# Final stage of a two-layer MoE kernel: residual of all 16 tiles into PSUM ahead of the expert rows, and the rows read back in eight transfers

**Profile.** One profiled execution on the slowest core, in us unless ns is written; L12 is line 12 of the kernel. 1 busy time (PEld: TensorE's weight loads), 2 busy tenths in 40 slices (PEclk: granted clock), 3 DMA queues, 4 the chain that ended last, 5 costly groups with the idle time before them and its releaser, 6 DMA issues.

```text
span 818.1 us, 13820 instructions
## 1 busy us (share of the span) xinstructions
PE 682.1 (83%) x4513; PEld 510.5 (62%) x4513; DVE 514.6 (63%) x1202; ACT 443.3 (54%) x929; POOL 491.7 (60%) x734
## 2 busy tenths in 40 slices
PE   6178889698888997787998988997986777999967
PEld 3166556465467886665665655664655656889956
DVE  2666676576465445376666756685746575899925
ACT  3346765565663653626777656554654432666514
POOL 5948787777757776955538457466467640355520
PEclk9599999899999998899999989998999697999989
DMA  5695483553270001263636635785455410344463
GB/s 169 195 281 135 122 196 90 138 141 77 78 124 8 1 1 64 90 118 113 176 87 174 170 72 142 183 184 149 126 177 150 121 52 27 104 150 157 143 225 116
DMA packets 55885, 102.82 MB, mean 126 GB/s; under 512 B 9796, under 2 KB 23880, under 8 KB 54696
## 3 DMA queue, kind: packets, MB, share of 16 engines
q1 hardware_dynamic: 42928, 73.09, 35.1%
q0 software_dynamic: 8416, 23.30, 10.0%
q10 hardware_dynamic: 4472, 5.54, 2.1%
HBM read 49.60 MB, written 45.01 MB: 116 GB/s over the span
## 4 chain that ended last, share of the span: by engine, by line
PE 49%; POOL 18%; DVE 12%; issue 10%; ACT 7%; DMA 4%; ACTq 1%; SPq 0%; POOLq 0%; DVEq 0%
PE ps L2121 5%; PE ps L2078 5%; PE ps L2518 5%; PE ps L2104 4%; PE ps L1953 4%; POOL prob L862 3%; PE ps L1974 3%; POOL fT L912 3%; PE ps L2535 3%; DVE negmax L1545 3%; PE ps L2245 3%; POOL rstd L846 2%; DVE den L1553 2%; PE ps L2228 2%; PE ps L2100 2%
## 5 line engine op out<-in xcount | busy, mean ns | idle before, releaser
L1545 DVE TENSOR_REDUCE negmax<-ps 128x2 fp32r<-128x512 f32 (+4 forms) x304 | 186.5, 625 | 116.7 <-PE ps L2078 113.4
L2078 PE MATMUL ps<-kT,qT 127*128 127x192 f32 (+5 forms) x512 | 159.7, 381 | 0.0
L1201 ACT ACTIVATE prob<-ps 128x512 f32<-128x512 f32 (+1 forms) x192 | 94.6, 524 | 68.9 <-PE ps L2104 67.6
L862 POOL TENSOR_SCALAR_AFFINE_SELECT prob<-prob 128x512 f32<-128x512 f32 (+1 forms) x192 | 112.7, 614 | 0.0
L2078 PEld LDWEIGHTS ps<-kT,qT 127*128 127x128 f32 (+1 forms) x512 | 98.5, 206 | 2.7
L1054 POOL DMA_INDIRECT token_y<-ys_sb,y_row x47 | 45.0, 958 | 71.7 <-DVE ys_sb L1908 71.1
L1197 ACT ACTIVATE prob<-ps 128x384 f32<-128x384 f32 (+1 forms) x128 | 65.2, 548 | 40.1 <-PE ps L2100 39.2
L2121 PE MATMUL ps<-prob,v_aug 128*32 128x256 f32 (+4 forms) x1024 | 79.7, 420 | 5.1 <-POOL prob L862 3.5
L2104 PE MATMUL ps<-qT,kT 128*128 128x512 f32 (+3 forms) x256 | 76.1, 355 | 7.0 <-ACT prob L1201 6.8
L857 POOL TENSOR_TENSOR carry_p<-neg_half 128x1 f32<-128x1 f32 x80 | 16.3, 204 | 92.1 <-ACT prob L1201 73.9
L2071 PE MATMUL ps<-band,ident_b 128*128 128x384 bf16 (+1 forms) x128 | 48.5, 379 | 25.8 <-DMA kT<-stack_k 19.0
(11 more groups left out here) (241 smaller groups left out, 1608.3 us busy)
## 6 DMA issues: line engine op xcount, KB each, us to landing
stack_q<-hi_sb SPq DMA_DIRECT2D x16, 512.0 KB, 2.9
turned_o<-oT SPq DMA_DIRECT2D x32, 256.0 KB, 2.1
stack_k<-hi_sb SPq DMA_DIRECT2D x12, 512.0 KB, 3.6
qT<-stack_q SPq DMA_DIRECT2D x16, 384.0 KB, 4.7
qT<-stack_q SPq DMA_DIRECT2D x32, 192.0 KB, 4.6
kT<-stack_k SPq DMA_DIRECT2D x32, 192.0 KB, 5.0
xs_sb<-slot_x SPq DMA_DIRECT2D x47, 129.0 KB, 2.1
w_sb<-in_w POOLq DMA_DIRECT2D x16, 352.0 KB, 3.4
```

The costliest lines, as they stand in the source:

```text
L862: ins = pool.affine_select(out=sel, in_=sel, compare_op=ALU.is_ge, fill=0.0, base=base, pattern=[[0, GH], [sign, hi_q - lo_q]], channel_mu ...
L1201: act.activation(prob1[:, part % PROB_BUFS, i % GH, 0:cols], ps[:, bank, 0:cols], ACT.Exp, scale=SCALE).then_inc(exped[1].sem, 1)
L1545: dve.tensor_reduce(out=negmax[:, g % 2, t, j * m:(j + 1) * m], in_=ps[:, k % 2, 0:m * n].rearrange("p (h n) -> p h n", n=n), axis=AX.X, o ...
L2078: ins = pe.matmul(dst[:, jj, :], qT[l][r][0:RAW_ROWS[l], k if l == 0 else k % 2, t * P:(t + 1) * P], kT0[r][0:RAW_ROWS[0], k0:k0 + n] if l ...
```

**Timings so far.**

| | before |
|---|---|
| median of 3 runs | 820.29 us (817.08 to 820.93) |
| time of the profiled execution | 820.18 us |
| its span | 818.1 us |
| TensorE matmul busy | 682.1 us (83%) |
| VectorE busy | 514.6 us (63%) |
| ScalarE busy | 443.3 us (54%) |
| GpSimd busy | 491.7 us (60%) |
| mean granted TensorE clock | 0.93 of full speed |

**Reference program.**

```
x = _layernorm(x + _L0_attn_ref(x, ...)); x = _layernorm(x + _L0_ffn_ref(x, ...))
x = _layernorm(x + _L1_attn_ref(x, ...)); x = _layernorm(x + _L1_ffn_ref(x, ...))

# in _L1_ffn_ref
topv, topi = jax.lax.top_k(sigmoid(x @ gate_w.T), 2); topv = topv / topv.sum(-1)
dw[t, topi[t]] = topv[t]
y = _mlp(x, sw1, sw2, sw3)                       # shared
for e in range(16): y = y + _mlp(x, w1[e], w2[e], w3[e]) * dw[:, e:e+1]

def _layernorm(x, eps=1e-5):                     # over the 256 channels
    return (x - mean(x)) / sqrt(var(x) + eps)
```

**Change tried.** The residual products of all 16 tiles come ahead of the wait for the rows, as eight products of 512 columns: each bank now holds a pair of tiles in its two halves, and no bank is used twice. The rows are read in eight transfers of two tiles (512 KB each), four issued by SyncE and four by ScalarE, and TensorE waits for them by pairs. VectorE starts the statistics of a pair only when both of its tiles are summed, where before it started a tile's when that tile was.

```diff
@@ -558,7 +558,7 @@
 
         dst_put = signal("dst_put")
         diag_put = signal("diag_put")
-        back_in = [signal(f"back_in{g}") for g in range(B)]
+        back_in = [signal(f"back_in{g}") for g in range(TT // 2)]
         y_step = signal("y_step")
         y_sum, y_var, y_rstd, y_shift, y_norm, y_out = (signal(n) for n in ("y_sum", "y_var", "y_rstd", "y_shift", "y_norm", "y_out"))
         y_root = signal("y_root")
@@ -692,8 +692,8 @@
             y_rows = ys_dram[0:2 * TOK, :].rearrange("(t p k) c -> p t k c", p=P, k=2)
             for r in range(4):
                 sp.wait_ge(ys_kept[r].sem, 16 * len(range(r, NS, 4)))
-            for g in range(0, B, 2):
-                sp.dma_start(back[:, g * NT:(g + 1) * NT, :, :], y_rows[:, g * NT:(g + 1) * NT, :, :]).then_inc(back_in[g].sem, 16)
+            for g in range(0, TT // 2, 2):
+                sp.dma_start(back[:, 2 * g:2 * g + 2, :, :], y_rows[:, 2 * g:2 * g + 2, :, :]).then_inc(back_in[g].sem, 16)
             for g in range(2 * B):
                 sp.wait_ge(y_norm.sem, 2 * g + 2)
                 rows = out[g // 2].rearrange("(t p) c -> p t c", p=P)[:, g % 2 * 2:g % 2 * 2 + 2, :]
@@ -1485,8 +1485,8 @@
             y_rows = ys_dram[0:2 * TOK, :].rearrange("(t p k) c -> p t k c", p=P, k=2)
             for r in range(4):
                 act.wait_ge(ys_kept[r].sem, 16 * len(range(r, NS, 4)))
-            for g in range(1, B, 2):
-                act.dma_start(back[:, g * NT:(g + 1) * NT, :, :], y_rows[:, g * NT:(g + 1) * NT, :, :]).then_inc(back_in[g].sem, 16)
+            for g in range(1, TT // 2, 2):
+                act.dma_start(back[:, 2 * g:2 * g + 2, :, :], y_rows[:, 2 * g:2 * g + 2, :, :]).then_inc(back_in[g].sem, 16)
             load_table(3, ACT.Sqrt)
 
             def root(pair):
@@ -1498,7 +1498,7 @@
                 if t % 2 == 0 and t + 2 < TT:
                     root(t // 2 + 1)
                 act.wait_ge(y_shift.sem, t // 2 + 1)
-                act.activation(y_all[:, t, :], ps[:, t % 8, 0:C], ACT.Identity, bias=shift2[:, t:t + 1],
+                act.activation(y_all[:, t, :], ps[:, t // 2, t % 2 * C:(t % 2 + 1) * C], ACT.Identity, bias=shift2[:, t:t + 1],
                                scale=rstd2[:, t:t + 1]).then_inc(y_norm.sem, 1)
 
 
@@ -1912,8 +1912,8 @@
             for pair in range(TT // 2):
                 t = 2 * pair
                 for n in (t, t + 1):
-                    dve.wait_ge(y_sum.sem, n + 1)
-                    dve.bn_stats(out=stats2[:, n, :], in_=ps[:, n % 8, 0:C]).then_inc(y_step.sem, 1)
+                    dve.wait_ge(y_sum.sem, t + 2)
+                    dve.bn_stats(out=stats2[:, n, :], in_=ps[:, pair, n % 2 * C:(n % 2 + 1) * C]).then_inc(y_step.sem, 1)
                 for n in (t, t + 1):
                     dve.wait_ge(y_step.sem, 4 * pair + 1 + n - t)
                     dve.bn_aggr(out=mv2[:, n, :], in_=stats2[:, n, :]).then_inc(y_step.sem, 1)
@@ -2545,16 +2545,15 @@
 
             pe.wait_ge(diag_put.sem, 2 * TT)
             pe.wait_ge(e_y.sem, NS)
-            for t in range(8):
-                pe.matmul(ps[:, t, 0:C], ident[:], y_all[:, t, :], start=True, stop=False)
+            for pair in range(TT // 2):
+                pe.matmul(ps[:, pair, :].rearrange("p (t c) -> p t c", c=C), ident[:], y_all[:, 2 * pair:2 * pair + 2, :],
+                          start=True, stop=False, skip_group_check=True)
             for t in range(TT):
-                if t >= 8:
-                    pe.wait_ge(y_norm.sem, t - 7)
-                    pe.matmul(ps[:, t % 8, 0:C], ident[:], y_all[:, t, :], start=True, stop=False)
-                if t % NT == 0:
-                    pe.wait_ge(back_in[t // NT].sem, 16)
-                pe.matmul(ps[:, t % 8, 0:C], diag_w[:, t, 0, :], back[:, t, 0, :], start=False, stop=False)
-                pe.matmul(ps[:, t % 8, 0:C], diag_w[:, t, 1, :], back[:, t, 1, :], start=False, stop=True).then_inc(y_sum.sem, 1)
+                if t % 2 == 0:
+                    pe.wait_ge(back_in[t // 2].sem, 16)
+                dst = ps[:, t // 2, t % 2 * C:(t % 2 + 1) * C]
+                pe.matmul(dst, diag_w[:, t, 0, :], back[:, t, 0, :], start=False, stop=False, skip_group_check=True)
+                pe.matmul(dst, diag_w[:, t, 1, :], back[:, t, 1, :], start=False, stop=True, skip_group_check=True).then_inc(y_sum.sem, 1)
 
 
 MADE_IDENT, MADE_EARLY, MADE = 4, 24, 38
```

**After the run.** The kernel now needs 0.97% less time.

The changed kernel takes 810.21 us (median of 5 runs, 809.78 to 813.72) against 820.29 us before in the same comparison (5 runs, 817.08 to 823.41). The ratio is 0.9903, with a 95% interval of 0.9875 to 0.993: faster by 5.7 to 10.3 us. Single executions of either kernel spread over 4 to 6 us, so the medians alone (10.1 us apart) say less than the ratio (8.0 us). The execution that was profiled is the slowest of the five, 813.72 us.

A forecast was written before the change was run, and what follows sets the result against it. The prediction took the tail as bound by the DMA until the first rows land, then by TensorE: 7.5 us gained there, less 0.4 us of drain, net some 7.1 us from 820.29 us; forecast 813.4 us, range 811.0 to 816.4 us.

The forecast's parts named there:

- What bounds the tail: Last 25 us: the end is set first by the DMA bringing the rows back, until 793.36 us, then by TensorE.
- Products out of the stretch, 3.4 us: TensorE's stretch of 40 products: the 8 late residual ones, 3.4 us at full clock, leave it.
- The first pair lands some 2.7 us sooner: Reads of the rows: 1 MB moves ahead of the first landing instead of 2 MB, so it comes near 790.6 us.
- The clock lost after the idle wait, 1.8 us: TensorE's 19.0 us stretch: 1.8 us was clock lost after the idle wait, and should go too.
- The residual work sets the start of the rows' products, 2.3 us sooner: Ahead of the rows: sixteen tiles' residual work ends near 791.1 us, partly at half clock; TensorE then starts on rows.
- The drain, 0.4 us longer: After the last product: both statistics of the last pair run there, giving back about 0.4 us; the other 5.7 us stays.
- The sum: Tail: 7.5 us gained by TensorE ending at 804.9 instead of 812.4 us, less 0.4 us, net some 7.1 us.
- half clock for the whole stretch on rows: Strongest way to the other side: TensorE's products on rows take 27.6 us instead of 13.8 us, time about 827 us.
- the transfers progress together and the first pair lands no sooner: Milder miss, in the reads of the rows: some 4 to 5 us of gain would be left.
- VectorE set the pace: Milder miss, in the stretch on rows: VectorE, now starting by pairs, sets the pace; no size given.

**Why the prediction was right, and where it missed.**

**The main cause.** The kernel is faster because the stretch between the issue of the reads of the expert rows and the end fell from 32.6 to 25.0 us. Three terms make that up: the rows land sooner, TensorE has less work behind them, and it doesn't lose its clock while it waits. Kernels with a part of the change, or with products of zeros that keep TensorE busy while it waits, set them apart. Times are of one profiled execution each, in us; the drain is the time from the end of the last product on. The last column is how much faster the whole kernel was than the kernel before timed beside it, by the ratio, with its 95% interval:

| kernel | issue to first product | products on rows | drain | issue to end | whole kernel faster by |
|---|---|---|---|---|---|
| before | 7.89 | 19.01 | 5.73 | 32.63 | |
| before, TensorE kept busy by zero products | 7.94 | 17.53 | 5.76 | 31.23 | 2.5 (0.6 to 4.4) |
| the same with eight transfers | 4.88 | 17.53 | 5.75 | 28.16 | 6.0 (3.7 to 8.2) |
| residual ahead, four transfers, zero products | 7.96 | 14.05 | 6.09 | 28.10 | 6.3 (4.0 to 8.6) |
| the whole change | 4.84 | 14.07 | 6.09 | 25.00 | 8.0 (5.7 to 10.3) |
| the whole change, second time | 5.47 | 13.97 | 6.02 | 25.46 | 6.1 (4.2 to 7.9) |
| eight transfers alone | 4.92 | 20.57 | 5.70 | 31.19 | 2.1 (0.1 to 4.2) |
| residual ahead alone | 7.84 | 15.76 | 6.05 | 29.65 | 2.0 (-0.7 to 4.7) |

With the clock kept, eight transfers are worth 3.1 us and the residual ahead 3.1 us (3.5 us of TensorE's work less 0.33 us of drain), and they add: 31.23 - 3.07 - 3.13 = 25.03 us against 25.00 us measured. The remaining 1.4 us is the clock: the whole change leaves TensorE idle only 0.92 us ahead of the rows, so it keeps 2.4 GHz, where it fell to half in the kernel before. Without zero products the eight transfers alone gained 1.4 us and the residual alone 3.0 us, 4.4 us together against 7.6 us for both at once, because each alone leaves an idle wait (4.41 and 3.90 us) behind which the first products on rows ran at 0.50 (1.2 GHz).

That the terms add so closely is shown by these single profiles and not by the times of whole kernels. All the gains from issue to end lie inside the intervals of the last column, but the intervals are too wide to tell either half with the clock kept (6.0 and 6.3 us) from the whole change (8.0 and 6.1 us).

- **What bounds the tail** (the DMA until the first row, then TensorE): right. After the change TensorE is busy 5.00 of 5 us and VectorE waits 0.28 us for it ahead of nearly every pair.
- **Products out of the stretch, 3.4 us:** right. 40 products take 17.53 us and 32 take 14.05 us at full clock, 3.5 us apart.
- **The first pair lands some 2.7 us sooner, as 1 MB moves ahead of it and not 2 MB:** right, 3.05 us, at the same 410 GB/s. At that rate 1 MB (1.05 million bytes) takes 2.6 us; no run shows where the other 0.5 us comes from. The Trainium skill, "DMA: Bandwidth & Descriptors", section "Queues, rings and completion order", says that on each DMA engine descriptors are consumed in ring order; by that rule an early small transfer isn't held up by those queued behind it, and the trace agrees with its first landing at 4.80 us where it was 7.85 us.
- **The clock lost after the idle wait, 1.8 us:** the mechanism was right, the term was too large. Keeping TensorE busy in the kernel before recovered 1.5 us of the 19.01 us. The forecast counted 40 products at full clock as 40 x 0.43 = 17.2 us, where they measure 17.53 us: half of the difference is that the last product lasts 0.59 us and not the 0.43 us at which they follow each other. The Trainium skill, "TensorE: Matmul & The Clock Gate", section "HAM oscillation — how this bites in real kernels", describes the pattern: TensorE waits for a DMA between two bursts of matmuls, and the next burst starts at the lower clock. The traces agree: 0.50 behind waits of 3.9 to 5.7 us, 1.00 behind 0.92, 1.34 and 2.68 us. The wait of 3.90 us followed a burst of 7.10 us, so a long burst ahead of the wait didn't prevent it.
- **The residual work sets the start of the rows' products, 2.3 us sooner:** this step missed in the first profile. The forecast took over the half-clock stretch of the kernel before (783 to 786 us) as fixed; in that execution the clock was 1.00 throughout, the eight products took 7.11 us and the landing set the start, 3.05 us sooner after the issue, with TensorE idle for 0.92 us. In a second execution half clock came back, the products took 8.80 us and did set the start, 2.4 us sooner. The two differ by 0.5 us at the end (25.00 and 25.46 us).
- **The drain, 0.4 us longer, as both statistics of the last pair now follow the last product:** right, 0.36 us.
- **The sum:** 7.1 us forecast from the tail, 7.6 and 7.2 us measured there in two executions. (The forecast of 813.4 us is 0.2 us above what 7.1 us from 820.29 us gives.) The median of 810.21 us lies 0.8 us under the low end of the range, 811.0 us. The further 2.5 us between the medians are not the tail's: the reads were issued at 786.6 us in one execution of the changed kernel and at 781.8 us in another, and with the ratio of 0.9903 the time is 812.3 us from 820.29 us; a second comparison gave 812.35 us against 818.03 us (0.9926, 0.9904 to 0.9949), 1.5 us less between the medians than the tail of its profile gains. The prediction took the place of the tail from one profile, and its low end left too little for this spread. The spread goes with TensorE's clock: of 31 executions of the kernel before, the ten shortest average 816.5 us at a mean granted clock of 0.931, the ten longest 822.0 us at 0.919. Why the clock differs from one execution to the next was not tried.
- **The other outcomes it allowed for:** half clock for the whole stretch on rows (827 us) did not occur, though half clock for 6 us did in the kernel with the eight transfers alone. That the transfers progress together and the first pair lands no sooner did not occur (4.80 against 7.85 us), nor did VectorE set the pace (it waited for TensorE, as above).

**What to carry to other kernels.**

Where an engine waits for a DMA and then runs without a gap to the end, move work that needs no such data into the wait: it leaves the path. On TensorE it can also save the clock of the first products behind the wait, if little idle time is left: here 0.92 us of it cost nothing, but the 3.90 us that the residual work alone left cost 1.7 us. Splitting the read so that the first piece lands early paid in full here only with TensorE busy most of the time until then: it was worth 1.4 us alone and 3.1 us with the clock kept. When single executions differ by more than the change, measure it from the last common event (here the issue of the reads) to the end.

**What the runs showed of the hardware.**

- How long half clock lasts is not the same each time. After idle waits of 3.9 and 4.4 us it covered 3.5 us and 6.2 us of uninterrupted products (788.89 to about 792.4 us with the residual alone, 787.33 to about 793.5 us with the eight transfers alone), and after the 5.69 us of the kernel before 3.0 us. The first two cost 15.76 - 14.05 = 1.7 us and 20.57 - 17.53 = 3.0 us.
- Products of zeros keep the clock as well: with 11 of them in the wait (4.91 us, 2.68 us of idle time left) it stayed at 1.00.
- A busy TensorE can be at half clock too: 0.50 in 780 to 781 us of the second execution of the changed kernel, busy 1.00, and 1.00 in the first execution at the same point of the program. Of the eight profiles three have about 3 us of half clock there, in the residual products. Why they differ was not tried.
- An fp32 product of 512 columns costs what two of 256 cost: eight took 7.11 us, 0.89 us each, where one of 256 takes 0.43 us.
